# First-layer routing from the transposed input alone, with rows gathered from the input and statistics taken behind the gathers

## What was changed

The first router no longer reads the rows: all sixteen transposed units have a place of their own in `xe` and are requested at once, the gate product has 8 columns in place of 10, and no mean, variance or weight is computed before the gathers. The gathers of the first layer read `x` itself; each slot tile gets a second indirect gather for its eight logit margins, from the new DRAM tensor `lgt`. Mean and inverse deviation are then computed on the gathered slots (`slots_stats` on DVE, `slots_rstd` on POOL, which stands ahead of the scatters 0 and 1 of the expert before), and the routing weight comes from a Tanh on ScalarE and five small DVE operations. Results of the first layer are scattered to `x1`, into which `x` is copied from DRAM to DRAM. The places of a group move behind the picks of the next.

```diff
 PICK, SLOT, PLACE = 8, 7, 3
+CHOOSE = 5
 PG = 8
-TWIN = 2
-LW = E + 2
-NX = 4
+WIDE = E
...
+        x1 = nc.dram_tensor("x1", (N, D), F32, kind="Internal").ap()
+        lgt = nc.dram_tensor("lgt", (N, E), F32, kind="Internal").ap()
...
+        xt_w = KD * 2 * P
+        xt = [lent[:, u * xt_w:(u + 1) * xt_w].rearrange("p (k n) -> p k n", k=KD) for u in range(U)]
+        wgw = lent[:, U * xt_w:U * xt_w + KD * WIDE].rearrange("p (k n) -> p k n", k=KD)
...
             def transposed(u):
 
-                after(sp, r_lg, u - NX + 1)
-                sp.dma_start(xt[u % NX], x_t[bass.ds(u * P, P)].rearrange("p (k n) -> p k n", k=KD)).then_inc(s_xt[u % NX], 16)
-
-            def rows(c):
-
-                sp.dma_start(xe[:, tiles(c), 0:D], x_rows[:, tiles(c)]).then_inc(s_x[c], 16)
-
-            transposed(0)
+                sp.dma_start(xt[u], x_t[bass.ds(u * P, P)].rearrange("p (k n) -> p k n", k=KD)).then_inc(s_xt[u], 16)
+
             sp.dma_start(wgs[:], wg).then_inc(s_wg, 16)
-            for u in range(1, NX):
+            for u in range(U):
...
             def keep(n):
 
                 t0, w = groups(n)
-                sp.wait_ge(rt_pick, PICK * (n + 1))
+                sp.wait_ge(rt_pick, picked(n + 1, 0))
                 sp.dma_start(xg_rows[:, t0:t0 + w], xe[:, t0:t0 + w, :]).then_inc(s_xg, 16)
 
-            for u in range(NX, U):
-                transposed(u)
-                if u % 2 == 0 and u // 2 + 1 < C:
-                    rows(u // 2 + 1)
-                if u == 9:
-                    weights1(Turn(0, 0, 0))
-                if u == U - 3:
-                    keep(0)
+            def margins(n):
+
+                t0, w = groups(n)
+                sp.wait_ge(rt_pick, picked(n, 2))
+                sp.dma_start(lgt_rows[:, t0:t0 + w, :], dl0[:, t0:t0 + w, :]).then_inc(s_lg, 16)
+
+            weights1(Turn(0, 0, 0))
             sp.dma_start(raw2[:], wa).then_inc(s_wa, 16)
             sp.dma_start(wot_s, wot).then_inc(s_wa, 16)
             sp.dma_start(bq_s, bqkv.partition_broadcast(P)[:, 0, :]).then_inc(s_wa, 16)
             sp.dma_start(bo_s[:, 0:D], bo.partition_broadcast(P)[:, 0, :]).then_inc(s_wa, 16)
             sp.dma_start(bos[:], bot).then_inc(s_wa, 16)
-            sp.wait_ge(s_const, 2)
-            keep(1)
-            keep(2)
+            for n in range(PN):
+                margins(n)
             sp.wait_ge(r_lg, U)
-            sp.dma_start(w2_first, w12[0:P, KD * F:]).then_inc(e_raw2, 16)
-            keep(3)
             for ffn in range(2):
-                sp.wait_ge(s_xg, 16 * (PN, PN + NG)[ffn])
+                if ffn == 1:
+                    sp.wait_ge(s_xg, 16 * NG)
                 biases(Turn(ffn, 0, 0))
                 sp.wait_ge(e_xa[0], 16 * GA * (Turn(ffn, 0, 0).n + 1))
+                if ffn == 0:
+                    sp.wait_ge(s_lg, 16 * PN)
+                    sp.dma_start(w2_first, w12[0:P, KD * F:]).then_inc(e_raw2, 16)
...
+                    for c in range(0, C, 2):
+                        part = slice(TC * c, TC * c + 2 * TC)
+                        sp.dma_start(x1_rows[:, part], x_rows[:, part]).then_inc(s_copy, 16)
...
                 b = e % 2
                 rows = P if j < ST - 1 else TAIL
-                g_.indirect_dma_start(out=xs[0:rows, b, j, :], out_offset=None, in_=xg,
+                width = (D, ROW)[n]
+                g_.indirect_dma_start(out=xs[0:rows, b, j, 0:width], out_offset=None, in_=(x, xg)[n],
                                       in_offset=bass.IndirectOffsetOnAxis(
                                           ap=row_idx[0:rows, e * ST + j:e * ST + j + 1], axis=0),
                                       bounds_check=N - 1, oob_is_err=False).then_inc((e_xa if j < GA else e_xs)[b], 16)
+
+            def gather_margins(e, j):
+
+                rows = P if j < ST - 1 else TAIL
+                g_.indirect_dma_start(out=xs[0:rows, e % 2, j, LOG:MEAN], out_offset=None, in_=lgt,
+                                      in_offset=bass.IndirectOffsetOnAxis(
+                                          ap=row_idx[0:rows, e * ST + j:e * ST + j + 1], axis=0),
+                                      bounds_check=N - 1, oob_is_err=False).then_inc(e_lg[e % 2], 16)
+
+            def slots_rstd(e, gi):
+
+                t0, t1 = GROUPS[gi][2:]
+                pool.wait_ge(e_ve, 2 * e + gi + 1)
+                v = xs[:, e % 2, t0:t1, RSTD]
+                g_.tensor_tensor(v, v, half[:, 0:t1 - t0], ALU.pow).then_inc(e_rs, 1)
...
-                g_.indirect_dma_start(out=(xg, out)[ffn], out_offset=bass.IndirectOffsetOnAxis(
+                g_.indirect_dma_start(out=(x1, out)[ffn], out_offset=bass.IndirectOffsetOnAxis(
                     ap=row_idx[0:rows, e * ST + j:e * ST + j + 1], axis=0),
-                    in_=ro[0:rows, y % NRO, 0:(ROW, D)[ffn]], in_offset=None,
+                    in_=ro[0:rows, y % NRO, 0:D], in_offset=None,
                     bounds_check=N - 1, oob_is_err=False).then_inc(e_out[y % NRO], 16)
...
             def results(ffn):
 
                 pool.wait_ge(rt_used, 5 * (ffn + 1))
-                pool.wait_ge(s_xg, 16 * (PN, PN + NG)[ffn])
+                if ffn == 1:
+                    pool.wait_ge(s_xg, 16 * NG)
                 for e in range(EC):
                     for j in range(ST):
                         gather(ffn, e, j)
+                        if ffn == 0 and (e, j) == (0, SURE - 1):
+                            slots_rstd(0, 0)
+                    if ffn == 0:
+                        if e == 0:
+                            pool.wait_ge(s_lg, 16 * PN)
+                        for j in range(ST):
+                            gather_margins(e, j)
+                            if e == 0 and j == GA:
+                                slots_rstd(0, 1)
+                if ffn == 0:
+                    pool.wait_ge(s_copy, 16 * C // 2)
                 if ffn == 1:
                     pool.wait_ge(s_x2st, 16 * C)
                 first, end = NY * E * ffn, NY * E * (ffn + 1)
                 for y in range(first, end + 2):
                     if y < end:
+                        e, p = y // NY % E, y % NY
+                        if ffn == 0 and p < 2 and e + 1 < E:
+                            slots_rstd(e + 1, p)
                         scatter(ffn, y)
-                        if y // NY % E + EC < E:
-                            gather(ffn, y // NY % E + EC, y % NY)
+                        if e + EC < E:
+                            gather(ffn, e + EC, p)
+                            if ffn == 0:
+                                gather_margins(e + EC, p)
                     if y >= first + 2:
                         scattered(y - 2)
                     if ffn == 0 and y == end - (ST - 2):
                         rstd(a_ve, a_rs, 0, 0, 2)
 
-            for c in range(C):
-                rstd(r_ve, r_rs, c, TC * c, TC)
             results(0)
...
-            def row_variance(g, c):
-
-                act.wait_ge(r_mn, g + 1)
-                act.wait_ge(s_x[c], 16)
-                for t in range(TC * c, TC * c + TC):
-                    after(act, r_var, variances(c) + t - TC * c)
-                    s_.activation(junk, xe[:, t, 0:D], ACT.Square, bias=xe[:, t, MEAN:MEAN + 1], scale=-1.0,
-                                  accum_out=xe[:, t, RSTD:RSTD + 1]).then_inc(r_var, 1)
-
...
+            def slots_tanh(x):
+
+                act.wait_ge(e_od, x.g + 1)
+                s_.activation(odds[:], odds[:], ACT.Tanh, scale=0.5).then_inc(e_th, 1)
...
+                    for k in range(KD):
+                        w1_hi(first, k)
...
-                    for k in range(KD):
-                        w2_hi(first, k, w2_first)
...
+                if ffn == 0:
+                    for k in range(KD):
+                        w2_hi(first, k, w2_first)
+                    slots_tanh(first)
...
+            def landed(x, gi):
+
+                if gi == 0:
+                    dve.wait_ge(e_xa[x.b], 16 * GA * (x.n + 1))
+                else:
+                    dve.wait_ge(e_xs[x.b], 16 * (ST - GA) * (x.n + 1))
+
+            def slots_stats(x, gi):
+
+                b, (t0, t1) = x.b, GROUPS[gi][2:]
+                landed(x, gi)
+                for j in range(t0, t1):
+                    v_.bn_stats(stats[:, j - t0, :], xs[:, b, j, 0:D]).then_inc(e_st, 1)
+                dve.wait_ge(e_st, ST * x.g + t1)
+                dve.sem_inc(e_sd, 1)
+                for j in range(t0, t1):
+                    v_.bn_aggr(xs[:, b, j, MEAN:RSTD + 1], stats[:, j - t0, :]).then_inc(e_ag, 1)
+                dve.wait_ge(e_ag, ST * x.g + t1)
+                v = xs[:, b, t0:t1, RSTD]
+                v_.tensor_scalar(v, v, EPS, None, ALU.add).then_inc(e_ve, 1)
+
+            def slots_margins(x):
+
+                dve.wait_ge(e_lg[x.b], 16 * ST * (x.n + 1))
+                dve.wait_ge(e_rs, 2 * x.g + 2)
+                v_.tensor_tensor(odds[:], xs[:, x.b, :, LOG:MEAN],
```

(163 more changed lines are left out.)

46 lines of the change are left out of this document (21 added, 25 removed).

## What the kernel has to compute

```python
def ffn(x, wg, W1, b1, W2, b2):              # E = 8 experts, F = 1024, N = 4096
    capacity = int(N / E * 1.25) + 1         # 641
    logits = x @ wg
    scores = softmax(logits)
    top1 = argmax(scores); combine_w = scores[top1]
    rank = position of the row among the rows of its expert
    valid = rank < capacity
    eb = rows of x placed by (top1, rank)    # (E, capacity, D)
    h = gelu(eb @ W1 + b1)
    y = h @ W2 + b2
    return where(valid, y[top1, rank], 0) * combine_w

x = x + 0.5 * ffn(layernorm(x), ...)
x = x + attention(layernorm(x), ...)         # per head: sum(q*k) * v, then @ Wo + bo
x = x + 0.5 * ffn(layernorm(x), ...)
```

## Baseline

| | |
|---|---|
| median of 3 runs | 659.54 us (658.1 to 660.37) |
| profiled execution, its own time | 661.85 us |
| its span | 660.1 us |
| PE busy | 606.1 us (92%) |
| DVE busy | 433.3 us (66%) |
| ACT busy | 418.6 us (63%) |
| POOL busy | 275.5 us (42%) |
| mean granted TensorE clock | 0.969 |

### Its profile

One profiled execution on the slowest core, in us unless ns is written; L12 is line 12 of the kernel. 1 busy time (PEld: TensorE's weight loads), 2 busy tenths in 40 slices (PEclk: granted clock), 3 DMA queues, 4 the chain that ended last, 5 costly groups with the idle time before them and its releaser, 6 DMA issues.

```text
span 660.1 us, 14782 instructions
## 1 busy us (share of the span) xinstructions
PE 606.1 (92%) x4554; PEld 583.1 (88%) x4555; DVE 433.3 (66%) x1100; ACT 418.6 (63%) x943; POOL 275.5 (42%) x279
## 2 busy tenths in 40 slices
PE   7847899999999999978999998689999999999993
PEld 6835899999999999967998897489999999999993
DVE  1565585866767768637788868458575786676841
ACT  1653666767766877636777775287468668576740
POOL 1226324454454761333243422343446465445122
PEclk9997799999999999989999998699999999999997
DMA  9983333325335433137112022332343352433000
GB/s 288 373 324 106 142 98 109 118 101 183 101 103 165 123 114 123 57 90 246 43 56 100 33 100 100 134 118 98 103 162 90 125 174 59 155 113 98 25 19 19
DMA packets 35131, 80.65 MB, mean 122 GB/s; under 512 B 8964, under 2 KB 23436, under 8 KB 29952
## 3 DMA queue, kind: packets, MB, share of 16 engines
q1 hardware_dynamic: 26368, 63.13, 28.9%
q0 software_dynamic: 8704, 16.79, 8.0%
HBM read 61.16 MB, written 23.74 MB: 129 GB/s over the span
## 4 chain that ended last, share of the span: by engine, by line
PE 77%; DVE 8%; ACT 5%; DMA 4%; issue 3%; POOL 1%; DVEq 0%; ACTq 0%; POOLq 0%; SPq 0%
PE bank L1241 23%; PE bank L1242 23%; PE bank L1243 23%; PE bank L1246 4%; ACT shapes L528 2%; DMA xe<-xg,row_idx 1%; DMA xg<-xe 1%; ACT xe L545 1%; PE bank L1256 1%; PE bank L1317 1%; DVE at_lo L844 1%; DMA xg<-xe,row_idx 1%; PE bank L1473 1%; DVE w1l L882 1%; POOL xe L444 0%
## 5 line engine op out<-in xcount | busy, mean ns | idle before, releaser
L545 ACT ACTIVATE xe<-bank,b1s 128x256 f32<-128x256 f32 (+1 forms) x256 | 126.8, 495 | 98.9 <-PE bank L1243 98.3
L917 DVE TENSOR_TENSOR lo_part<-xe,hi_part 128x256 fp32r<-128x256 f32 (+1 forms) x256 | 111.6, 453 | 99.8 <-ACT hi_part L551 99.8
L1241 PE MATMUL bank<-w2h,hi_part 128*128 128x256 f32 (+1 forms) x584 | 165.9, 284 | 0.9 <-DVEq L949 0.9
L1242 PE MATMUL bank<-w2l,hi_part 128*128 128x256 f32 (+1 forms) x584 | 165.1, 283 | 0.0
L1243 PE MATMUL bank<-w2h,lo_part 128*128 128x256 f32 (+1 forms) x584 | 164.6, 282 | 0.0
L1241 PE MATMUL bank<-zth,w1h 128*128 128x256 f32 (+1 forms) x512 | 154.7, 302 | 6.1 <-DVE ztl L908 6.1
L1243 PE MATMUL bank<-zth,w1l 128*128 128x256 f32 (+1 forms) x512 | 153.6, 300 | 0.0
L1242 PE MATMUL bank<-ztl,w1h 128*128 128x256 f32 (+1 forms) x512 | 153.1, 299 | 0.0
L450 POOL DMA_INDIRECT xe<-xg,row_idx x96 | 118.9, 1239 | 41.5 <-issue 28.4
L551 ACT CAST hi_part<-xe 128x256 fp32r<-128x256 f32 (+1 forms) x256 | 110.4, 431 | 12.8 <-ACT xe L545 2.3
L1241 PEld LDWEIGHTS bank<-w2h,hi_part 128*128 128x128 f32 (+1 forms) x584 | 108.8, 186 | 1.9 <-issue 1.1
(11 more groups left out here) (170 smaller groups left out, 1019.3 us busy)
## 6 DMA issues: line engine op xcount, KB each, us to landing
raw<-w SPq DMA_DIRECT2D x31, 1024.0 KB, 5.2
xg<-xe SPq DMA_DIRECT2D x7, 1072.0 KB, 5.1
arena<-x_t SPq DMA_DIRECT2D x16, 256.0 KB, 4.2
xe<-x SPq DMA_DIRECT2D x8, 512.0 KB, 6.0
out<-xe SPq DMA_DIRECT2D x8, 512.0 KB, 2.9
xe<-xg SPq DMA_DIRECT2D x7, 512.0 KB, 6.8
xe<-b SPq DMA_DIRECT2D x16, 128.0 KB, 3.1
xe<-xg,row_idx POOLq DMA_INDIRECT x96, 3.8
```

The lines of the kernel that those rows point to most:

```text
L545: s_.activation(h, bank[2 + i % 4][:, 0:c1 - c0], ACT.Gelu, bias=b1s[:, x.b, f:f + 1]).then_inc(e_g, 1)
L917: v_.tensor_tensor(hl[:, f, c0:c1], hbuf[:, i % NH, 0:c1 - c0], hh[:, f, c0:c1].bitcast(F32), ALU.subtract).then_inc(e_hl, 1)
L1241: t_.matmul(o, ah, bh, start=first, stop=False)
L1242: t_.matmul(o, ah, bl, start=False, stop=False)
```

## Forecast, written ahead of the run

The prediction took TensorE's waits for roots in GpSimd's queue to outweigh the earlier start: -8 us, plus 24 us in six experts and 4 us in the first, +20 us from 659.5 us; 679 us, range 651 to 694 us.

## Timing with the edit

Slower: a run takes 6.1% more time than it did.

The kernel became slower: 700.04 us (698.9 to 701.74, 4 runs) against 659.95 us (658.1 to 660.88, 4 runs) on the same chip, a ratio of 1.061 (95% interval 1.058 to 1.065), or +40.1 us. The profiled execution has a span of 697.1 us, 37.0 us more than before; it is the fastest of the four, and the profiled one before took 661.85 us, so some 3 us of the 40.1 stand in neither profile.

A forecast was written before the change was run, and what follows sets the result against it.

The forecast's parts named there:

- VectorE's added work: In VectorE's queue, added statistics on gathered slots and weight operations: said to cost a little, no separate size given.
- The earlier start: Before layer 1: first gathers at about 42 us, 11 us earlier; about 3 us given back, so experts start 8 us earlier.
- A root behind scatters and gathers: In the expert loop: normalizing waits for GpSimd's root behind three scatters and six gathers, until about 174 us.
- The case that the prediction named against itself: GpSimd's queue drains before the root is due, added gathers filling idle time: 652 us; 0.2 chance given for faster.
- The price of a turn: In the expert loop: TensorE stands about 4 us in each of six experts, 24 us; period 26.6 becomes 31 us.
- a slack of 2 us: Between normalizing the next expert's slots and TensorE's transposes: under 2 us of lateness absorbed before TensorE stands.
- the sum: Whole kernel: -8 us of earlier start and +28 us of TensorE standing, +20 us from 659.5 us.
- the last three pairs of transfers: End of an expert before the change: three scatter and gather pairs occupy GpSimd from 160.94 to 168.56 us.
- The first expert: First expert of layer 1: 4 us more lost, its root standing behind all gathers of the second.

## Afterwards

### Why the direction was right and the size wrong

**The main cause.** The change put six more indirect gathers and two inverse roots for each expert into GpSimd's queue, and made VectorE wait for a root at the end of it. GpSimd then had 29.04 us of work without a pause (one turn, 186.92 to 215.96 us) and waited 3.84 us for the next result, which VectorE computes only behind the normalizing that needs the root: a period of 32.8 us, where the six turns took 27.1 us on average before. With the margin gathers left out and the root not awaited the kernel took 664.1 us instead of 700.0. With VectorE's added statistics and weights left out but the queue kept it took 697.0 us, and the six turns took 196.6 us instead of 196.8. So the queue costs 36 us with VectorE's added work in place. It costs 49 us without that work (697.0 against 647.9), since the two overlap; VectorE's added work is almost hidden behind the queue.

**The earlier start: right.** The prediction said that gathers would begin at about 42 us instead of 53.4, and experts 8 us earlier. They began at 42.05 us, and the first product of layer 1 at 53.12 instead of 62.21 us, 9.1 us earlier. With neither the queue's effects nor VectorE's added work the kernel took 647.9 us, 0.980 times the 660.5 us of the kernel before on the same chip: the start is worth 12.6 us if nothing gives it back.

**A root behind scatters and gathers: right in mechanism.** The prediction said that normalizing the next slots would wait for a root behind three scatters and six gathers. The trace shows that: nine transfers in an unbroken row from 203.80 us on and the root behind them at 215.21 us, although VectorE had the variance at 213.12 us; normalizing at 215.99 us, and TensorE idle for 3.43 us. The same instructions with four margin gathers moved behind the root took 687.2 us, 12.9 less. The case that the prediction named against itself, that the queue drains before the root is due, did not come: GpSimd waited for nobody from a turn's first scatter to that root.

**The price of a turn: too small.** This is the step that failed. The prediction took 4 us for each of six turns, from the lateness of the root less a slack of 2 us, and so a period of 31 us. It was 32.8 us; the six turns lost 34.3 us instead of 24. This is the largest miss of the sum, 10.3 us. TensorE's standing itself was nearly right, 26.4 us in the six turns; the rest is TensorE's busy time, 170.4 us instead of 162.5. But the way to the price was wrong. I had counted only the last three pairs of transfers and taken the rest of the turn as it was. In fact GpSimd had no slack left after its first scatter of a turn, so root, normalizing, weight part, next result and first scatter form a closed loop with the queue: load plus the one wait. The load, too, was larger than 18 transfers at 1.33 us and two roots at 1 us (26 us, an estimate from durations of the kernel before), because single instructions of GpSimd were stretched: one gather took 3.22 to 3.56 us in each of the six turns, where the next ones took 1.02.

**The first expert: too small.** The prediction gave 4 us; from the first product of layer 1 to the first scatter it lost 10.4 us, the second largest miss. The variance for the second expert was ready at 76.99 us, its root ran at 83.34 us behind all twelve transfers of that expert, and TensorE stood for 6.86 us. With VectorE's added work left out and the queue kept, this stretch took 31.6 us instead of 34.8, so about 3 us are that work and 7 us the queue (24.4 us before). The granted clock of TensorE in it was 0.75, against 0.78 before, so it explains little.

**The clock: left out, and not what sets the period.** After a stop of 3.43 us TensorE was granted 0.61 for 4.19 us and did 22 matmuls there, against 37 in the next 4.35 us. In the six turns before the change the clock was 1.00, after it 0.97. But the first two turns kept 1.00 and took 33.3 and 32.9 us, no less than the other four (32.2 to 32.9 us at 0.93 to 0.96), and with VectorE's added work left out the six turns took 196.6 us at 0.93. TensorE has no part in the loop between GpSimd and VectorE, and the loop takes as long at either clock.

**VectorE's added work: called a little, and not little.** It is 3.1 us beside the full queue (700.0 against 697.0), but 16.3 us once the queue is out of the way (664.1 against 647.9), 9.5 of them in the six turns. That is why 664.1 us is not faster than before: the 12.6 us of head start are spent on it. Which part of it costs most, the statistics or the weights, was not tried apart.

### What to carry to other kernels

An engine that is 42% busy over the whole run, and 51% in the loop (82.8 of 162.5 us), can have no room: add what the change puts on it to one period of the steady loop, its own issue gaps of 0.3 us included, and compare with the period. The load alone is not enough: here the 26 us estimated from old durations still fit into 27.1, and the way back of 3.8 us did not. If a result that others wait for is put into the queue of an engine that also issues transfers, the period becomes that engine's load plus the way from its result back to its next input. Where such a result is small, order is the cheapest remedy: moving four gathers behind it gave 12.9 us back without leaving any work out.

### What the runs showed of the hardware

An indirect transfer that nothing disturbs costs GpSimd about the same whatever it moves: 1.00 us for 128 rows of 32 bytes (L471), 1.02 us for 128 rows of 1 KB (L463), 0.94 us for two rows, each with 0.3 us of issue. Small transfers are paid by their number.

Some of GpSimd's instructions took much longer beside VectorE operations with two inputs in SBUF. In each of the six turns one gather did, 3.22 to 3.56 us; the other gathers of rows took 1.07 us on average. VectorE's timeline beside the gather of 3.55 us (194.12 to 197.67 us) in the changed kernel:

```profile
194.15 1.20 DVE L904 TENSOR_TENSOR w2l<-raw,w2h 128x1024 fp32r<-128x1024 f32 x1
195.28 1.08 DVE L974 TENSOR_TENSOR lo_part<-xe,hi_part 128x256 fp32r<-128x256 f32 x3
196.29 0.47 DVE L987 SCALAR_TENSOR_TENSOR xe<-xe 128x256 f32<-128x256 f32 x1
196.97 0.48 DVE L995 SCALAR_TENSOR_TENSOR xe<-bank,xe 128x256 f32<-128x256 f32 x1 [0.21 <-DVE xe L987]
```

Likewise a root took 2.16 us from 47.91 us on, beside a VectorE operation of 1.75 us from 47.73 us on, and ended 0.59 us after it; another took 0.75 us with no such neighbour. In the Trainium skill, "SBUF — State Buffer", section "Who interferes with whom", a VectorE instruction with two SBUF inputs contends with a GpSimd instruction that reads SBUF. These two overlaps agree with that. But a scatter took only 1.11 us from 199.76 us on, with such a VectorE operation beside it until 200.64 us, so an overlap alone does not always stretch. No run here isolates it, and how much of the 29.04 us is due to it stays open.
